# State-space stage: three of the 32 drive products of a period are made by VectorE instead of GpSimd

**Profile.** The page is one execution under the profiler, slowest core; times in us unless marked ns, Lnnn a source line. Parts: engine busy times, 40 slices in busy tenths (PEclk is TensorE's granted clock), DMA queues, the critical chain, the costliest instruction groups (busy, mean ns, idle before and its releaser), DMA issues.

```text
span 1508.6 us, 18705 instructions
## 1 busy us (share of the span) xinstructions
PE 1197.1 (79%) x6584; PEld 860.1 (57%) x6584; DVE 1103.0 (73%) x1494; ACT 803.7 (53%) x1130; POOL 842.9 (56%) x556
## 2 busy tenths in 40 slices
PE   3596797877969779688676549999475988899888
PEld 1154565655646567466466427777364656676555
DVE  3199999999999999999999311111246896977882
ACT  2557676685765858657565213333134545545442
POOL 1198888998998979879799321110476330200000
PEclk9789898998989989899888769999756999999999
DMA  4174625135252342342413112332111010000000
GB/s 144 71 280 155 224 84 198 64 124 211 78 199 91 119 173 91 139 178 106 184 61 116 41 57 79 109 101 83 44 39 27 15 28 15 10 12 15 15 15 22
DMA packets 61695, 143.92 MB, mean 95 GB/s; under 512 B 7719, under 2 KB 42935, under 8 KB 49318
## 3 DMA queue, kind: packets, MB, share of 16 engines
q1 hardware_dynamic: 55590, 128.84, 24.4%
q0 software_dynamic: 6016, 13.94, 2.8%
HBM read 122.01 MB, written 21.50 MB: 95 GB/s over the span
## 4 chain that ended last, share of the span: by engine, by line
PE 35%; DVE 26%; POOL 20%; issue 12%; ACT 4%; DMA 1%; POOLq 0%; DVEq 0%; ACTq 0%; SPq 0%
DVE hs L965 12%; POOL dB L595 11%; PE pE L1424 6%; PE pH L1415 6%; PE pJ L1330 3%; PE pO L1489 3%; PE pD L1536 2%; POOL gx L655 2%; PE pY L1266 2%; PE pG L1521 2%; POOL slots_in L630 2%; DVE dl L1012 2%; POOL rstd L603 2%; PE pJ L1286 1%; DVE pv L1215 1%
## 5 line engine op out<-in xcount | busy, mean ns | idle before, releaser
L595 POOL TENSOR_TENSOR dB<-wu,brep 128x1024 f32<-128x1024 f32 x256 | 599.9, 2380 | 53.0 <-DVE hs L965 29.6
L965 DVE TENSOR_TENSOR_SCAN hs<-dA,dB 128x1024 f32<-128x1024 f32 x256 | 567.7, 2270 | 17.3 <-issue 8.4
L714 ACT ACTIVATE dA<-dl,A 128x1022 f32<-128x1022 f32 x256 | 285.1, 1115 | 152.9 <-DVE hs L965 151.2
L1266 PE MATMUL pY<-ident,hs 128*128 128x128 f32 x2048 | 280.9, 288 | 62.4 <-DVE yzT L1026 33.2
L1266 PEld LDWEIGHTS pY<-ident,hs 128*128 128x128 f32 x2048 | 250.0, 150 | 109.8 <-DVE yzT L1026 40.8
L678 POOL TENSOR_TENSOR rsB<-veB,halfs 128x4 f32<-128x4 f32 x16 | 16.2, 1015 | 249.2 <-DVE nmB L1153 249.2
L1330 PE MATMUL pJ<-xnT,w_tap 128*128 128x512 f32 x256 | 120.3, 616 | 3.3 <-ACT zs L793 2.5
L844 ACT ACTIVATE he<-pH,b 128x512 f32<-128x512 f32 x96 | 65.8, 687 | 105.6 <-PE pH L1415 104.4
L643 POOL DMA_DIRECT2D slots_out<-ye x24 | 18.2, 757 | 171.1 <-DVE ye L1124 162.8
L630 POOL DMA_INDIRECT slots_in<-xn,sidx x64 | 64.3, 1005 | 68.7 <-DVE gwt L1095 54.7
L1424 PE MATMUL pE<-w,he 128*128 128x128 f32 x768 | 89.5, 275 | 0.0
(11 more groups left out here) (183 smaller groups left out, 1917.0 us busy)
## 6 DMA issues: line engine op xcount, KB each, us to landing
brep<-b_rows SPq DMA_DIRECT2D x96, 1024.0 KB, 4.8
slots_in<-xn SPq DMA_DIRECT2D x12, 512.0 KB, 8.7
xe<-slots_in SPq DMA_DIRECT2D x24, 256.0 KB, 3.4
slots_out<-ye POOLq DMA_DIRECT2D x24, 256.0 KB, 2.5
xres<-in_L_attn_x_dram SPq DMA_DIRECT2D x8, 512.0 KB, 4.3
w<-in_L_ffn_w_dram SPq DMA_DIRECT2D x16, 256.0 KB, 3.0
out_dram<-xres SPq DMA_DIRECT2D x16, 256.0 KB, 2.3
slots_in<-xn,sidx POOLq DMA_INDIRECT x64
```

What stands on the lines that cost most here:

```text
L595: pool.tensor_tensor(dB[i % NM][:, :], wu[g.par][:, h, :], brep[n // 2 % NR][:, n % 2, :], ALU.mult).then_inc(m_mul, 1)
L714: act.activation(dA[i % NA][:, :, 1:L], dl[g.par][:, h, :].rearrange("p (b t) -> p b t", b=SEQ)[:, :, 1:L], ACT.Exp, scale=A[:, N * h + n: ...
L965: dve.tensor_tensor_scan(hs[i % NB][:, :], dA[i % NA][:, :, :].rearrange("p b t -> p (b t)"), dB[i % NM][:, :], 0.0, ALU.mult, ALU.add).th ...
L1266: last = pe.matmul(pY[:, k, :], hs[i % NB][:, k * 128:(k + 1) * 128], ident[:, :], is_transpose=True, start=(i % N == 0 and k % 4 == 0), s ...
```

**Old kernel.**

- median of three runs: 1509.05 us
- profiled execution: 1510.38 us, span of its trace 1508.6 us
- VectorE (DVE) busy: 1103.0 us, 73% of the span
- GpSimd (POOL) busy: 842.9 us, 56%
- TensorE (PE) matmul busy: 1197.1 us, 79%
- ScalarE (ACT) busy: 803.7 us, 53%
- products dB (line 595, GpSimd): 256, 599.9 us
- scans hs (line 965, VectorE): 256, 567.7 us

**Computes.**

```python
delta = softplus(xh @ W_dt + b_dt)
def step(h, inp):
    d_t, b_t, u_t = inp
    dA = exp(d_t[:, :, None] * A)
    dBu = d_t[:, :, None] * b_t[:, None, :] * u_t[:, :, None]
    h = dA * h + dBu
    return (h, h.sum(-1))
_, ys = scan(step, h0, (delta, Bmat, xh))
y = ys + xh * D
y = y * silu(z)
```

**Patch.** The products of tiles 5, 16 and 23 of every period are left out of GpSimd's loop and made by VectorE, each directly ahead of the scan that reads it. They are counted on a semaphore of their own, m_dmul, and whoever waited for a number of products now waits for both counts (`products`). The wait for the repeated rows of B is taken out into `rows_there` and is made for every tile.

```diff
--- before.py
+++ after.py
@@ -320,7 +320,8 @@
         NOW_DVE, NOW_ACT, NOW_PE = steps("now_dve", DVE_SIDE, 0), steps("now_act", ACT_SIDE, 0), steps("now_pe", PE_SIDE, 0, ("uD0", "uD1"))
         POST_DVE, POST_POOL = steps("post_dve", DVE_SIDE, -1), steps("post_pool", POOL_SIDE, -1)
         POST_ACT, POST_PE = steps("post_act", ACT_SIDE, -1), steps("post_pe", PE_SIDE, -1)
-        m_exp, m_mul, m_scan, m_sum = (sem(n) for n in ("m_exp", "m_mul", "m_scan", "m_sum"))
+        m_exp, m_mul, m_dmul, m_scan, m_sum = (sem(n) for n in ("m_exp", "m_mul", "m_dmul", "m_scan", "m_sum"))
+        DVE_TILES = (5, 16, 23)
         NS = NH * N
 
 
@@ -445,6 +446,15 @@
                         eng.wait_ge(S.sem, S.upto(q_, by))
                         return
 
+        def products(eng, tiles):
+
+            whole, rest = tiles // NS, tiles % NS
+            own = len(DVE_TILES) * whole + sum(i < rest for i in DVE_TILES)
+            if tiles > own:
+                eng.wait_ge(m_mul, tiles - own)
+            if own and eng is not nc.vector:
+                eng.wait_ge(m_dmul, own)
+
         def settle(eng):
 
 
@@ -463,6 +473,11 @@
                         q = p + AHEAD[name]
                         if 0 <= q < G:
                             side(Group(q), name)
+
+        def rows_there(eng, g, h, c):
+
+            use = 0 if h == 0 and c < NR else 2 if h == 1 and c < NR else 1
+            eng.wait_ge(s_br[c % NR], 16 * (3 * g.off + use + 1))
 
         def state_at(i):
 
@@ -489,7 +504,7 @@
                 buf = chunk % NR
                 if use or g.least(1):
                     before = {0: 3 * N // 2 + 2 * chunk + 2 - NS, 1: 2 * (chunk - NR) + 2, 2: N + 2 * chunk + 2}[use]
-                    sp.wait_ge(m_mul, g * NS + before)
+                    products(sp, g * NS + before)
                 sp.dma_start(brep[buf][:, :, :].rearrange("p n t -> p (n t)"),
                              b_rows[g.par, chunk:chunk + 1, :].to_broadcast([128, 2 * GT])).then_inc(s_br[buf], 16)
 
@@ -583,12 +598,10 @@
 
             def main(g, i):
                 h, n = i // N, state_at(i)
-                if i % N == 0:
-                    pool.wait_ge(PRE_DVE.sem, PRE_DVE.upto(g, f"w{h}"))
-                if n % 2 == 0:
-                    c = n // 2
-                    use = 0 if h == 0 and c < NR else 2 if h == 1 and c < NR else 1
-                    pool.wait_ge(s_br[c % NR], 16 * (3 * g.off + use + 1))
+                if i in DVE_TILES:
+                    return
+                pool.wait_ge(PRE_DVE.sem, PRE_DVE.upto(g, f"w{h}"))
+                rows_there(pool, g, h, n // 2)
                 at = g.off * NS + i
                 if at >= NM:
                     pool.wait_ge(m_scan, at - NM + 1)
@@ -768,7 +781,7 @@
                     j = int(name[2])
                     h, c = j // 2, j % 2
                     if q.least(2):
-                        act.wait_ge(m_mul, (q - 1) * NS)
+                        products(act, (q - 1) * NS)
                     act.wait_ge(PRE_PE.sem, PRE_PE.upto(q, f"dt{j}"))
                     act.activation(dl[par][:, h, c * 512:(c + 1) * 512], bank(f"dt{j}"), ACT.Abs, bias=c_bdt(h))
                     done(act.activation(wu[par][:, h, c * 512:(c + 1) * 512], bank(f"dt{j}"), ACT.Relu, bias=c_bdt(h)))
@@ -958,8 +971,15 @@
 
             def main(g, i):
                 at = g.off * NS + i
+                if i in DVE_TILES:
+                    h, n = i // N, state_at(i)
+                    rows_there(dve, g, h, n // 2)
+                    dve.wait_ge(PRE_DVE.sem, PRE_DVE.upto(g, f"w{h}"))
+                    dve.tensor_tensor(dB[i % NM][:, :], wu[g.par][:, h, :], brep[n // 2 % NR][:, n % 2, :], ALU.mult).then_inc(m_dmul, 1)
+                    dve.wait_ge(m_dmul, g.off * len(DVE_TILES) + DVE_TILES.index(i) + 1)
+                else:
+                    products(dve, at + 1)
                 dve.wait_ge(m_exp, at + 1)
-                dve.wait_ge(m_mul, at + 1)
                 if at >= NB:
                     dve.wait_ge(m_sum, at - NB + 1)
                 dve.tensor_tensor_scan(hs[i % NB][:, :], dA[i % NA][:, :, :].rearrange("p b t -> p (b t)"), dB[i % NM][:, :], 0.0,
```

**Effect.** The kernel now needs 3.7% more time.

The changed kernel takes 1562.18 us (median; 1560.7 to 1565.3) against 1509.53 us (1508.58 to 1511.09) measured beside it: ratio 1.0374, 95% interval 1.0336 to 1.0413, so 53 us slower.

A forecast was written before the change was run, and what follows sets the result against it. VectorE was taken to bound the state-space stage. 50 us of new products, less 20 us of scans' waits and 4 us of stretching, gave +26 us, so 1535 us, range 1508 to 1558.

The forecast's parts named there:

- VectorE bounds the stage: State-space stage, eight periods of about 98 us: VectorE is never free, busy 384.9 us of the 400 from 230 to 630.
- The kernel gets slower, by 26 us: Whole kernel: added work less what is given back is +26 us, so 1535 us; chance of slower 0.77.
- A new product costs 2.1 us, 50 us in all: VectorE, directly ahead of its scans: 24 added products at about 2.1 us, 6.3 us in a period, 50 us in all.
- Given back: State-space stage: scans' waits for GpSimd shrink by 20 us, stretching of other VectorE instructions by perhaps 4 us.
- the row that I read as waits for GpSimd: VectorE's scans wait 10.2 us in four periods; about 2.5 us in a period, 20 us in all, was to come back.
- My sum: Whole kernel: 50 us of new products, less 20 us of scans' waits and 4 us of stretching, +26 us.
- The other side that I had named: State-space stage: most stretching and waits, about 12 us in a period, vanish, products cost 1.22 us; some 25 us less, 1484 us.

**Why the prediction was wrong.**

The kernel takes 1562.2 us instead of 1509.5 us. The main cause, shown by two experiments, is a wait inside VectorE's new products: 24 products of 128x1024 f32 with both inputs in SBUF took 95.4 us, 3.98 us each, where an undisturbed one takes 1.2 us, because GpSimd was running its own products from SBUF. With one of their inputs taken from PSUM instead, in the same place and number (their result then leaves out B), they took 1.19 to 1.22 us each and the kernel 1501.6 us. With the operands of the change, but GpSimd held back until VectorE's product was done, they took 1.25 us on average and the kernel 1502.6 us. Either takes about 60 us off the changed kernel.

Point by point:

- "VectorE bounds the stage": right. Between 230 and 630 us it was busy 384.9 us of 400 before, 391.8 us after (GpSimd 362.7 us before, where I had added up 362.8). VectorE's changes add up to 54.5 us, near the 55.1 us between the two spans: +95.4 us of products, -29.3 us in its other instructions, -11.6 us in the scans' idle time.
- "The kernel gets slower, by 26 us": the direction was right, the size half of what came; 1535 us was forecast with a range up to 1558, and 1562.2 us lies above it.
- "A new product costs 2.1 us, 50 us in all": this is the step that failed, by a factor of almost two. I saw that VectorE's instructions wait while a GpSimd product runs, and put the price between the shortest (1.22 us) and the mean (2.41 us) of the addition for dl. The silent assumption was that VectorE waits at most for the one product that is running. Mostly it waits until GpSimd stands still: 16 of the 24 products ended only 1.1 us after GpSimd's row of work had ended, and these took 83.0 of the 95.4 us. In the changed kernel a product begun at 382.75 us ended at 387.96 us, and GpSimd's two products back to back ended at 386.87 us; in the kernel before, a comparison on 64 columns begun at 349.29 us took 6.43 us, until a row of five products of GpSimd ended at 355.64 us. The mean of 3.76 us for that comparison, longer than a single GpSimd product of 2.37 us, already said so, and I cited it without drawing the conclusion. The mean of 2.41 us for the addition hid the same: between 230 and 630 us eight of its nine took 1.20 to 2.00 us, and one took 9.72 us, through four products of GpSimd.
- How long the row of GpSimd's products is, is set by its four buffers: it goes on until it needs a scan that VectorE has not made. After each of the 16 GpSimd's next instruction began 2.5 us after VectorE's product had ended, when the scan behind it was done. Placed directly ahead of a scan, VectorE's product therefore mostly waits 4.1 to 4.7 us, for the rest of one product and the whole of the next or for two, and 1.1 us of its own follow. After the product begun at 382.75 us GpSimd stood still for 3.59 us.
- "Given back", 24 us, 20 of them from the scans' waits for GpSimd: with the three products made by nobody the kernel took 1482.4 us, 26.4 us less than the kernel before. The size of GpSimd's relief by itself was near, but by luck, for its parts were wrong. The scans' idle time fell by 5.8 us (17.3 to 11.5), VectorE's busy time by 21.7 us (1103.0 to 1081.3). The whole kernel before had only 17.3 us of idle time ahead of its scans, so 20 us could not come from there, and the row that I read as waits for GpSimd puts 6.9 of its 10.2 us down to "issue" and names ScalarE and TensorE for most of the rest.
- In the changed kernel 41 us were given back (29.3 us in VectorE's other instructions and 11.6 us in the scans' idle time), and they need not come from the relief: with GpSimd making all 32 products again and VectorE repeating the three, 37 us were given back and the kernel took 1559.7 us, 2.5 us less than the changed kernel and within its uncertainty. There VectorE's products were 7.6 us shorter in all (87.8 to 95.4 us), so the relief may still have brought some 5 us (an estimate from these two differences). With VectorE's products at 1.2 us, 38 and 39 us were given back, so long products are not needed for it either. The cause of this part stays open. My sum would have come out near the truth with 95 for 50 and 41 for 24: +54 us.
- The other side that I had named, products of 1.22 us and 1484 us, needed the waits gone. With the products at 1.2 us the kernel took 1501.6 and 1502.6 us, 0.4 to 0.5% faster than before, because even then 24 of them cost some 20 us of VectorE's time (1482.4 us to 1501.6 us) against a gain of 26 us.

The rule behind the wait is in the Trainium skill, SBUF — State Buffer, section "Who interferes with whom": an instruction of VectorE with two SBUF inputs contends with a GpSimd instruction that reads SBUF, one with at most one SBUF input does not. The traces agree: 3.98 us on average with two SBUF inputs, 1.19 to 1.22 us with one of them in PSUM during a row of five GpSimd products. It also fits the scans, whose dA lies in PSUM: 2.27 us in every kernel here. The section "SBUF: two separate sides" of the same page says that whichever of the two starts first gets the ports "for the whole instruction" and that the other blocks. In this case GpSimd kept VectorE out for longer than one instruction, through two products in one case and through the last three of a row of five in the other; here the measurement decides. In other cases the traces agree with it. VectorE's product begun at 114.41 us, 0.05 us before the end of a GpSimd product, took 1.21 us, and the next of GpSimd's row of three was the one that waited: the row took 8.05 us instead of some 7.0. VectorE's product that started at 440.26 us took 1.21 us, and GpSimd's addition on 8 columns, begun 0.04 us later, took 1.22 us, where the same addition takes 0.20 us otherwise.

The kernel after, GpSimd's timeline, with that addition undisturbed and disturbed, and VectorE's product beside the latter:

```profile
428.31 0.20 POOL L614 TENSOR_TENSOR veps<-mv,epsc 128x8 f32<-128x8 f32 x1 [2.65 <-DVE mv L965]
...
440.30 1.22 POOL L614 TENSOR_TENSOR veps<-mv,epsc 128x8 f32<-128x8 f32 x1
```
```profile
440.26 1.21 DVE L978 TENSOR_TENSOR dB<-wu,brep 128x1024 f32<-128x1024 f32 x1
```

What stays open: why VectorE is kept out between two of GpSimd's instructions in most cases and let in in others was not tried. In the changed kernel it was let in between two products only early on (at 84, 114 and 178 us); from 276 us on it was let in only ahead of the small addition.

**What to carry to other kernels.**

Before moving an elementwise instruction from GpSimd to VectorE, look where its inputs lie: with both in SBUF its price is not its free duration (1.2 us here) but mostly the rest of GpSimd's uninterrupted row of work plus that duration (up to 5.8 us for the products of the change, 9.7 us for an addition of the kernel before), and the mean of a neighbouring instruction does not tell this, while each instruction set beside the other engine's timeline does. If it is moved all the same, keep GpSimd from starting a product just ahead of it, even with an added wait (1562 to 1503 us here, against 1509 us without the move), or take one input from PSUM. An instruction of 64 columns that takes longer than one of the other engine's instructions is a sign of such a queue in the kernel before.

**What was not expected of the hardware.**

- VectorE, once it waits, is mostly not let in between two of GpSimd's products that follow each other without a gap: it waited through two products (5.2 us, kernel after), through the last three of a row of five (6.43 us, kernel before) and through four (9.72 us, kernel before); with GpSimd making all 32 products and VectorE repeating three, the longest product took 8.53 us. It is no fixed rule: 8 of the 24 products of the kernel after were let in ahead of GpSimd's next instruction and took 12.4 us in all, the other 16 took 83.0 us.
- An added semaphore wait on GpSimd, 32.7 us of idle time in all, made the kernel 59.6 us faster than the changed kernel without it.
